# One fused convolution layer on eight cores: the gelu's loads started ahead, y put in groups, the constants cast by ScalarE

### Which function is being tuned?

```python
x = conv1x1(x, w_in) + b_in              # 64 -> C = 256 channels
xf = rfft2(x in 8 x 8 patches)           # per channel
x = irfft2(xf * fft_filter)              # one filter for each channel
x = conv7x7(x, w_dw, depthwise) + b_dw
x = gelu(x, exact)
y = conv1x1(x, w_out) + b_out            # 256 -> 64 channels
```

### Which lines change?

It has three parts.

- **Start.** SyncE waits for all seven constant DMAs before it issues x's strip 1. The three casts of constants and the cast of the tap table move from VectorE to ScalarE, right behind its split of strip 0. VectorE clears the margins first and then mixes.
- **Loads ahead.** `graw` is laid out with the channel half outermost and lies elsewhere in SBUF, on buffers of stage 2 that come free before its end. The half with channels 0 to 127 of the first three slots is loaded in stage 2, issued from ScalarE's queue behind the gelu of channels 245, 249 and 251. SyncE loads the rest, and all five slots at once (`EARLY = SLOTS`, before it was three, and slots 3 and 4 came behind the store of row 0).
- **y in groups.** Of the eight steps of a row, steps 0 to 2 and 5 to 7 are put by ScalarE, with one instruction for each three, and steps 3 and 4 by VectorE with one instruction. The put comes with the group's last step. The three steps of the first group fill columns 5 to 7 of each eight, VectorE's two fill columns 0 and 1, and the last group fills columns 2 to 4.

```diff
+            sp.wait_ge(loaded, 7 * DMA)
             load(1)
             load_biases(sp)
...
             for cut in range(CUTS):
                 split_hi(0, cut)
+            act.wait_ge(loaded, 7 * DMA)
+            for to, src, top in kinds:
+                act.copy(real(top), src).then_inc(high, 1)
+            act.copy(real(tap_tab[:]), tap_raw).then_inc(mixed, 1)
...
-            dve.wait_ge(loaded, 7 * DMA)
-            for to, src, top in kinds:
-                dve.tensor_copy(real(top), src).then_inc(high, 1)
+            for to in (filt_mov, wdw_mov):
+                dve.memset(to[:, C:], 0.0).then_inc(mixed, 1)
             for k, (to, src, top) in enumerate(kinds):
...
-            dve.tensor_copy(real(tap_tab[:]), tap_raw).then_inc(mixed, 1)
...
-    EARLY = BLK_X // LOAD + SLOTS - DIRECT // LOAD
+    EARLY = SLOTS
...
+    Y_GROUPS = ((0, HALO, 0), (HALO, 2, 1), (HALO + 2, BLK_X - HALO - 2, 0))
+    BY_ENGINE = [sum(1 for group in Y_GROUPS if group[2] == e) for e in range(2)]
+    FREE_EARLY, UP_TO_DIRECT, UP_TO_GRAW = 640, 256, 7264
+    TURN = (4, 1, 2, 3, 0)
+    AHEAD_AT = {C - 11: (0, C - 8, 0), C - 7: (1, C - 4, C), C - 5: (2, C - 4, C)}
...
-        graw = o.sbuf("graw", [128, SLOTS, KH, LOAD, TY - 1, TX])
+        graw = o.sbuf("graw", [128, KH, SLOTS, LOAD, TY - 1, TX])
...
+        def load_g(eng, i, f):
+            wait(eng, y_done, DIRECT + (i - SLOTS + 1) * LOAD if i >= SLOTS else 0)
+            px = (DIRECT + i * LOAD + FIRST_PX) % PX
+            for parity in range(2):
+                at = (px + parity * SHIFT) % PX
+                chans = g_dram[f * 128:(f + 1) * 128].rearrange("(i o) p t -> o i p t", o=2)[parity]
+                dst = graw[parity:128:2, KH - 1 - f, TURN[i % SLOTS]]
...
             for i in range(EARLY):
-                load_g(i)
+                for f in range(KH):
+                    if f or i >= len(AHEAD_AT):
+                        load_g(sp, i, f)
...
-                wait(pe, y_out[q % 2], (q - NB) // 2 + 1)
+                if q >= NB:
+                    r, xx = divmod(q, BLK_X)
+                    i = max(i for i, group in enumerate(Y_GROUPS) if group[0] <= xx)
+                    e = Y_GROUPS[i][2]
+                    pe.wait_ge(y_out[e], (r - 1) * BY_ENGINE[e] + sum(1 for group in Y_GROUPS[:i + 1] if group[2] == e))
...
-        def put_y(eng, q):
+        def put_y(eng, q, e):
             r, xx = divmod(q, BLK_X)
-            eng.wait_ge(y_done, q + 1)
-            wait(eng, y_stored[r % 2], DMA * (r // 2))
-            out = yb[r % 2 * D:(r % 2 + 1) * D].rearrange("p t (c x) -> p t c x", x=BLK_X)[:, :, :, (xx - HALO) % BLK_X]
-            return y_ps[0:D, q % NB, :], out.rearrange("p t c -> p (t c)")
+            for first, count, of in Y_GROUPS:
+                if of == e and xx == first + count - 1:
+                    eng.wait_ge(y_done, q + 1)
+                    wait(eng, y_stored[r % 2], DMA * (r // 2))
+                    at = (first - HALO) % BLK_X
+                    out = yb[r % 2 * D:(r % 2 + 1) * D].rearrange("p t (c x) -> p (t c) x", x=BLK_X)
+                    return y_ps[0:D, first:first + count, :].rearrange("p n a -> p a n"), out[:, :, at:at + count]
+            return None
...
+                if c in AHEAD_AT:
+                    i, parts_h, parts_e = AHEAD_AT[c]
+                    for sem in g_stored:
+                        act.wait_ge(sem, G_DMAS * DMA * C // KH // 2 // G_PAIRS)
+                    act.wait_ge(h_lo, parts_h)
+                    wait(act, e_lo, parts_e)
+                    load_g(act, i, 0)
```

More of the change, by code:

```diff
@@ L196, in conv_in_beside_composites @@
         cos_high, filt_high, wdw_high = spare[:, 0:COS], spare[:, COS:COS + C], spare[:, COS + C:COS + 2 * C]
+        kinds = ((cos_tab[:], cos_raw[:, 0:COS], cos_high), (filt_mov[:], filt_raw, filt_high),
+                 (wdw_mov[:], wdw_raw, wdw_high))
         h_view = h_dram.rearrange("g p y j b -> y p g (j b)")
@@ L408, in on_vector @@
                                          ).then_inc(mixed, 1)
-            dve.tensor_copy(real(tap_tab[:]), tap_raw).then_inc(mixed, 1)
-            for to in (filt_mov, wdw_mov):
-                dve.memset(to[:, C:], 0.0).then_inc(mixed, 1)
             for kind, a in steps:
@@ L554, in load_h @@
                           h_dram[k].rearrange("p y j b -> p (y j b)")).then_inc(h_loaded[k % H_SLOTS], DMA)
+        def load_g(eng, i, f):
[5 more added lines that the diff above has]
+                dst = graw[parity:128:2, KH - 1 - f, TURN[i % SLOTS]]
+                if i < LOADS - 1:
+                    eng.dma_start(dst.rearrange("p l t c -> p l (t c)"), chans[:, at:at + LOAD, :]
+                                  ).then_inc(gelu_loaded[i % SLOTS], DMA)
+                    continue
+                for l in range(LOAD):
+                    eng.dma_start(dst[:, l].rearrange("p t c -> p (t c)"), chans[:, at + l, :]
+                                  ).then_inc(last_loaded[l], DMA)
         def on_sync(sp):
@@ L568, in store_g @@
                                      ).then_inc(g_stored[p % G_PAIRS], DMA)
[L570 to L585 removed]
             def store_y(r):
[L589 to L590 removed]
+                for done, count in zip(y_out, BY_ENGINE):
+                    sp.wait_ge(done, (r + 1) * count)
                 sp.dma_start(y.rearrange("d (t s) w -> d t s w", s=BLK_Y)[:, :, r, :], yb[r % 2 * D:(r % 2 + 1) * D]
@@ L750, in on_scalar @@
                     act.copy(real(ghi[:, q % HI_SLOTS]), window(q)).then_inc(g_hi, 1)
-                if q >= LAG and (q - LAG) % 2 == 0:
-                    src, dst = put_y(act, q - LAG)
+                group = put_y(act, q - LAG, 0) if q >= LAG else None
+                if group:
+                    src, dst = group
                     act.activation(dst, src, ACT.Identity, bias=bias[:, 0:1]).then_inc(y_out[0], 1)
@@ L830, in on_vector @@
                     dve.tensor_tensor(real(window(q)), window(q), ghi[:, q % HI_SLOTS], ALU.subtract).then_inc(g_lo, 1)
-                if q >= LAG and (q - LAG) % 2 == 1:
-                    src, dst = put_y(dve, q - LAG)
+                group = put_y(dve, q - LAG, 1) if q >= LAG else None
+                if group:
+                    src, dst = group
                     dve.tensor_scalar(dst, src, bias[:, 0:1], None, ALU.add).then_inc(y_out[1], 1)
```

30 lines of the change are left out of this document (5 added, 25 removed).

### What does the profiler show before the change?

The page is one execution under the profiler, slowest core; times in us unless marked ns, Lnnn a source line. Parts: engine busy times, 40 slices in busy tenths (PEclk is TensorE's granted clock), DMA queues, the critical chain, the costliest instruction groups (busy, mean ns, idle before and its releaser), DMA issues.

```text
span 1261.4 us, 31816 instructions; the slowest of 8 cores (1258.6 to 1261.4 us)
## 1 busy us (share of the span) xinstructions
PE 1138.0 (90%) x13072; PEld 1020.6 (81%) x13072; DVE 930.8 (74%) x1279; ACT 739.0 (59%) x1006; POOL 28.0 (2%) x77
## 2 busy tenths in 40 slices
PE   2999988989969999999999999999999788887776
PEld 2998988989869999999999999999999633333332
DVE  4767776776766777777677777777777499998886
ACT  2656665656654555555555455555545388887775
POOL 0000000000020000000000000000000000000000
PEclk8998998999989999999999999999999899999999
DMA  9599999999988778778778877788786599999994
GB/s 201 137 258 282 293 257 298 243 296 279 301 259 260 237 232 250 238 226 246 240 238 230 250 238 236 237 241 238 237 247 191 156 326 315 331 332 326 327 313 116
DMA packets 252182, 320.27 MB, mean 254 GB/s; under 512 B 17964, under 2 KB 198790, under 8 KB 244998
## 3 DMA queue, kind: packets, MB, share of 16 engines
q1 hardware_dynamic: 238230, 245.04, 66.1%
q10 hardware_dynamic: 13808, 73.20, 19.7%
HBM read 156.42 MB, written 153.09 MB: 245 GB/s over the span
## 4 chain that ended last, share of the span: by engine, by line
PE 67%; DVE 11%; DMA 10%; issue 6%; ACT 3%; SPq 2%; ACTq 0%; DVEq 0%
PE out_ps L633 49%; PE in_tp L303 5%; DMA y<-h_last 5%; PE out_ps L679 4%; PE in_psx L276 3%; DVE h_last L833 3%; PE in_psx L277 3%; DVE out_graw L830 2%; DMA hidden<-in_h_first 2%; PE in_tp L296 2%; DMA hidden<-h_last 2%; ACT out_ghi L750 2%; DVE in_xsplit L389 2%; PE in_tp L311 1%; DMA h_last<-wdw_t 1%
## 5 line engine op out<-in xcount | busy, mean ns | idle before, releaser
L633 PE MATMUL out_ps<-sp_hi,sp_ehi 64*128 64x272 f32 (+9 forms) x3072 | 465.7, 297 | 10.6 <-DVE sp_lo L820 10.6
L633 PE MATMUL out_ps<-sp_lo,sp_ehi 64*128 64x272 f32 (+9 forms) x3072 | 460.5, 293 | 0.0
L633 PE MATMUL out_ps<-sp_hi,sp_elo 64*128 64x272 f32 (+9 forms) x3072 | 459.4, 293 | 0.0
L733 ACT ACTIVATE sp_g<-out_ps,b_dw 128x561 f32<-128x561 f32 x256 | 186.5, 730 | 292.7 <-PE out_ps L633 289.6
L633 PEld LDWEIGHTS out_ps<-sp_hi,sp_ehi 64*128 64x128 f32 (+1 forms) x3072 | 298.1, 178 | 16.0 <-issue 10.7
L633 PEld LDWEIGHTS out_ps<-sp_hi,sp_elo 64*128 64x128 f32 (+1 forms) x3072 | 299.1, 178 | 0.0
L633 PEld LDWEIGHTS out_ps<-sp_lo,sp_ehi 64*128 64x128 f32 (+1 forms) x3072 | 298.9, 178 | 0.0
L679 PE MATMUL out_ps<-out_ghi,out_w_parts 128*64 128x512 f32 x512 | 166.4, 406 | 59.3 <-DVE out_graw L830 46.3
L787 DVE TENSOR_TENSOR sp_elo<-sp_eraw,sp_ehi 64x448 fp32r<-64x448 f32 (+1 forms) x256 | 144.1, 564 | 59.7 <-ACT sp_ehi L697 53.6
L679 PEld LDWEIGHTS out_ps<-out_ghi,out_w_parts 128*64 128x64 f32 x512 | 61.9, 136 | 137.8 <-DVE out_graw L830 89.5
L276 PE MATMUL in_psx<-in_w_hi,in_xsplit 128*128 128x256 f32 x512 | 140.8, 304 | 30.4 <-DVE in_xsplit L389 16.0
(11 more groups left out here) (58 smaller groups left out, 1200.3 us busy)
## 6 DMA issues: line engine op xcount, KB each, us to landing
out_graw<-gelu SPq DMA_DIRECT2D x108, 528.0 KB, 10.5
sp_h<-hidden ACTq DMA_DIRECT2D x41, 960.0 KB, 7.1
hidden<-in_h_first SPq DMA_DIRECT2D x64, 512.0 KB, 6.0
hidden<-h_last SPq DMA_DIRECT2D x56, 512.0 KB, 6.6
gelu<-sp_g SPq DMA_DIRECT2D x128, 214.5 KB
gelu<-sp_g SPq DMA_DIRECT2D x128, 181.5 KB
sp_h_third<-hidden ACTq DMA_DIRECT2D x21, 960.0 KB, 7.2
in_xs<-x SPq DMA_DIRECT2D x32, 512.0 KB, 8.2
```

The lines of the kernel that those rows point to most:

```text
L633: return pe.matmul(bank[0:rows * BLK_X, r0 + down - t0:r1 + down - t0, 0:cols], real(weights[:, at * BLK_X:(at + rows) * BLK_X]), real(v[p ...
L733: act.activation(g[:, c // 2 % G_PAIRS, c % 2], ps[:, c % BUFS, AT[c % 2]:AT[c % 2] + TY * TROW].rearrange("p (t c) -> p t c", c=TROW)[:, ...
```

### What were the times without the change?

| | before |
|---|---|
| median of 3 runs | 1270.42 us (1269.94 to 1273.09) |
| profiled execution, its own time | 1263.81 us |
| its span, first to last instruction | 1261.4 us |
| span of the eight cores | 1258.6 to 1261.4 us |
| TensorE busy | 1138.0 us, 90% of the span |
| VectorE busy | 930.8 us, 74% |
| ScalarE busy | 739.0 us, 59% |
| moved to and from HBM | 309.5 MB |

### What was predicted before the run?

Last-stage rows were taken as bound first by VectorE (14.8 us), then by the DMA (16.5 us). Gains of 2.5 us (start), 2.5 (y 12 earlier) and 4.5 (tail) sum to 9.5, giving 1261 us, range 1253 to 1270.

### Faster or slower?

Run time stayed within half a per cent, down by 0.43%.

The change made the kernel faster by 0.43%: 1263.82 us median of 6 runs (1263.04 to 1267.62), beside 1270.18 us (1269.06 to 1273.09) of the kernel before. The ratio is 0.9957, with a 95% interval of 0.994 to 0.9973, which on 1270 us is a gain of 5.5 us (3.4 to 7.6). It isn't the quotient of the two medians; that one is 0.9950, a gain of 6.4 us, and lies in the interval too. The forecast was 1261.0 us, a gain of 9.5.

What follows compares the result with a forecast made beforehand.

Steps and rivals of the forecast that it cites:

- The pace of a row: Last stage: TensorE idles 1.25 us twice a row, so a row takes 13.8 us against 15.25.
- What bounded a row before: Last stage of the kernel before: VectorE's 14.8 us a row bounds early rows of 15.25 us, the DMA's 16.5 later ones.
- The groups' price: Last stage: ScalarE's put of three steps takes 1.5 us, between bounds of 1.47 and about 3.5.
- Rival 3: Last stage: the group at columns 2 to 4 is slow, 2.1 us, a row 14.4 us; 1262.6 us in all; chance 0.14.
- The tail: End of last stage: from the last put waiting for y, 24.5 us remain instead of 29.1; gain taken as 4.5 us.
- y 12 lands 2.5 us earlier: Last stage: the store of y's row 12 lands 2.5 us earlier, 2 from an earlier step 20 and 0.5 from backlog.
- The loads ahead buy almost nothing: Stage 2 into last stage: of 9.9 us of DMA time loaded ahead, some 7 turn into idle DMA before slots free.
- Rival 2: Last stage: the loads ahead pay in full, 9.9 us instead of 2.5, as the DMA bounds everything; 1254 us; chance 0.07.
- The start: Start of the kernel: constants land 1 us earlier, ScalarE evicts the first filter unit 1.5 us earlier, clock adds 1; 2.5 us.
- rival 1: Start gives nothing: a strip issued behind the constants never delayed them, its lateness eats the 1 us; 1263.4 us; chance 0.17.
- rival 5: Start: TensorE's clock doesn't fall, so the gain there is 6 us instead of 2.5; 1257.5 us; chance 0.08.
- Rival 4: Last stage: ScalarE becomes the bound, a put takes 3.5 us, a row 17.8; slower, 1297 us; chance 0.05.

Runs made afterwards that it cites:

- lag of 3: Changed kernel with the puts of y three steps behind the cast instead of two: 1255.17 us, ratio 0.9858 to the kernel before.
- single puts and a lag of 3: Changed kernel with the puts of y one by one and three steps behind the cast: 1265.08 us, ratio 0.9928 to the kernel before.
- the shift by three floats: Changed kernel with the row buffer of y moved up by three floats in SBUF, PSUM left as it is: 1263.41 us, run once.
- start alone: Changed kernel with y's groups and the loads ahead undone, new layout and place of `graw` kept: ratio 0.9987 to the kernel before.
- groups alone: Changed kernel with the new start and the loads ahead undone, new layout and place of `graw` kept: ratio 0.9968 to the kernel before.
- loads ahead alone: Changed kernel with the new start and y's groups undone, new layout and place of `graw` kept: ratio 1.0003 to the kernel before.

### Why the prediction came out as it did

The forecast was 2.8 us too low, 1261.0 against 1263.8, with the sign right and the time in its range. Of the gain of 9.5 us the ratio leaves 5.5. Most of what is missing lies in the last stage.

*The pace of a row: wrong, 13.8 us forecast, 15.26 and 15.04 in turn measured.* This is the step that failed. "It idles put - 0.24, twice a row" holds for ScalarE's two puts: with the 0.18 of a block's end 1.70 us behind the put of 2.07 (the formula gives 1.83) and 1.37 behind that of 1.58 (1.34). But the price of one put was 0.5 us too low, and "twice a row" had to be three times. VectorE's put of two steps stands ahead of its subtraction, 1.3 us, and TensorE runs dry behind it for 0.71 + 0.18 us. The working gave VectorE a load of 11.0 us a row and concluded that it was out of the way. A load below the row says that an engine isn't the bound by sum; it says nothing about one instruction that stands between two others at a lag of two steps. By the measured idles the row is 11.3 + 1.70 + 1.37 + 0.89 = 15.26. That a lag of 3 removes it, 12.1 us a row and 0.9858, shows that the lag and not the DMA set this pace. Later, where the DMA was to set it, a row takes 16.5 us as forecast (stores of y at 1112.15 and, six rows on, at 1211.00).

*What bounded a row before: VectorE with 14.8 us, right in part.* With single puts and a lag of 3 VectorE is without idle time and a row takes 14.0 to 14.6 us. The rest, up to 15.25, was the lag, which the forecast saw only for the new kernel.

*The groups' price: 1.5 us forecast, 1.58 and 2.07 measured.* Right for columns 5 to 7, wrong for 2 to 4. Rival 3 had named it, with a chance of 0.14 and 2.1 us. Its price is measured to 0.03 us, and the shift by three floats shows the cause. The rule of the Trainium skill (Advanced Engine Details and Errata, SBUF Cachelines), that accesses have to hit a 16-byte line twice to run at full rate, agrees with the trace in all three groups and in both placements. The chance was too small because the rows of known pairs were trusted more than the address.

*The tail: 4.5 us forecast, 2.8 measured in the profiled executions.* The structure held on the core that ended last: the wait is that of steps 112 to 114, and 13 steps remain. At 15.26/8 = 1.91 us each they are 24.8, where 24.2 were measured and 23.0 forecast; the last put adds its 0.5. The error is that of the pace again.

*y 12 lands 2.5 us earlier: not shown.* Step 20 came 1.4 us sooner, not 2. The put that waits began at 1228.47 us, later than in the profile of before (1225.10) and earlier than in that of start alone (1233.21), which runs the same last stage as before. Those two are 8.1 us apart, so one execution of each can't carry this term. Nor is the wait that of the same row on all cores. The parts alone give a better measure: groups and loads ahead together 3.7 us where the forecast had 7.0 for this and the tail.

*The loads ahead buy almost nothing: right.* They were issued under ScalarE's idle time, raised the share from 0.40 to 0.79, and reappear as idle DMA between 1026 and 1034 us. Alone they measure 1.0003 (0.9987 to 1.0019). Rival 2, 9.9 us, is excluded.

*The start: 2.5 us forecast, 1.7 measured (-0.8 to 4.2).* The order of events was as described. The constants landed 1.5 us earlier, not 1; the strip was there at 27.11 us (27.2 forecast); the eviction came at 28.56 (28.9). So rival 1's first half, that a strip behind the constants never delays them, is against the trace, and with it the rule that was weighed there (the Trainium skill, DMA: Bandwidth & Descriptors, Two DMAs through the same engine are not ordered) in the reading that descriptors which start in order can't slow those ahead; "pipelined", its other half, fits. Its worth stays open between nothing and 4.2 us: the interval of the start alone allows for both, and in the profiled executions of before and after the 1.9 us can't be followed to the end of the first stage, as the first gelu starts at 381.6 us in both, as a mean over the eight cores. Four profiles from one chip say more. With the old start (groups alone, loads ahead alone) ScalarE evicts the first unit at 31.7 and 32.1 us and the first gelu starts at 386.3 and 385.7; with the new one (start alone, lag 3) at 29.8 and 29.6 and at 382.5 and 383.0, all means over eight cores. There the head start reaches the end of the first stage. The cores of one profile differ by up to 12.5 us at that point, so that its size stays uncertain.

*The clock:* it still fell, against rival 5. The busy time by window of after at the start (answers to the earlier trace rows):

```profile
24.00:26.00 2.00, 2.00 (x9) 2.00 (x10) 0.14 (x1) 0.41 (x1) 0.00 (x0) 0.50 1.16 184
...
28.00:30.00 2.00, 2.00 (x14) 2.00 (x14) 1.71 (x2) 2.00 (x4) 0.00 (x0) 0.69 1.18 191
30.00:32.00 2.00, 2.00 (x20) 2.00 (x19) 1.97 (x3) 1.79 (x3) 0.00 (x0) 1.00 1.15 190
```

TensorE had idled for 4.99 us before 23.96, was granted the level of 1.2 GHz when it started, and was back at 2.4 GHz by 30 us, where before it was there by 34. (DMA shares of 1.15 to 1.18 stand in these rows, so that 1.00 isn't the top of this measure.)

*Rival 4, slower:* excluded by the puts of 1.58 and 2.07 us. It had put the point of balance at a put of 2.1 us, where "a row equals today's 15.2". The row reached 15.2 with a mean put of 1.8 already, by the idle time that wasn't counted, and the kernel was faster all the same: a row's early pace was a poorer measure of the whole than the forecast took it for.

*The baseline.* The working took the difference between profiled execution and median, 6.6 us, as a constant of the kernel. It wasn't: after's profiled execution stands at its median. Since the forecast was made as a difference, this did no harm, but comparing the two spans, 1261.4 and 1262.0, would have said that the change gives nothing.

### What carries over to other kernels?

Where engines hand work to each other a few steps ahead, count for every instruction that stands outside the regular pattern what its successors wait, on each engine, against the steps that the next engine still holds: an engine with a light load still stops the chain. Here one more step of lead was worth as much again and more (0.9957 to 0.9858) as cutting 83 us of work from the puts with all else that the change did (1 to 0.9957). Before buffers for loads are added, look at what else uses the queue: here they delayed the stores whose buffers the engines wait for, and stopped costing only when the store buffers had grown too. Before a transfer gets a queue of its own, compare the packet sizes of the two queues: taking turns by packets starves the one with small packets.

### What did the runs show of the hardware?

- Writes of 4-byte elements in runs of three, from PSUM to SBUF: 1.03 ns an element on ScalarE where the three share a 16-byte line (1.58 us for 1,536), 1.35 where one of them stands alone in its own (2.07 us). On VectorE a pair costs 1.25 ns an element within a line (1.28 us for 1,024) and 2.0 across two (2.05 us). Single floats cost 2.4 to 2.5 on both the earlier trace rows.
- At a DMA share of 1.00 the rate differs from profile to profile, 318 and 325 GB/s as means over the eight cores with the same transfers in the last stage; whether that is the chip is open.
- Two full queues took turns by packets, 803 and 803 in 20 us, whatever their size: packets of 1,024 bytes got 0.82 MB through, packets of 8,448 bytes 5.42 MB. Stores of 1.05 MB issued from ScalarE's queue took up to 45.6 us to land beside SyncE's loads, and up to 26.1 us in one queue with them.
